# Own order of steps for the last batch's body in two attentions, and an earlier place for the scaling

### What does this kernel compute?

```python
x = x + attn_a(layernorm(x), ...)   # x: (8, 512, 128)
x = x + ffn(layernorm(x), Wr, Wg, Wu, Wd)
x = x + attn_b(layernorm(x), ...)
x = x + ffn(layernorm(x), Wr, Wg, Wu, Wd)

def ffn(x, Wr, Wg, Wu, Wd):
    scores = softmax(xt @ Wr.T)
    k_scores, k_ids = top_k(scores, 2)
    ...
    h = relu(g) * u                 # per expert
    out = combine of h @ Wd by the normalised scores
```

### Which lines change?

Both attentions get a second list, ORDER_END, that the body of the last batch takes in place of ORDER. In the first attention it moves, among others, exp 4 ahead of pv 1, pv 3 with sums 1 and recip 1 ahead of route 2, and r_norm, choose 0 and choose 1 backwards. In the second attention fin 0 stands ahead of exp 0, pv 1 directly behind pv 0, and scale 0 ahead of r_norm 0. There, too, the step scale 0 (reciprocal of the sums and multiply) of a batch now belongs to the body that makes its sums (m = b, at the end of ORDER) and no longer to the next one (m = r = b - 1).

```diff
--- before.py
+++ after.py
@@ -371,13 +371,21 @@
                              ("exp", 6), ("bcast", 0), ("scale", 0), ("max", 4), ("exp", 7), ("route", 2), ("scatter", 0),
                              ("max", 5), ("pv", 3), ("sums", 1), ("scatter", 1), ("max", 6), ("scatter", 2), ("max", 7),
                              ("recip", 1), ("scatter", 3), ("max_t", 0), ("free", 0))
+                    ORDER_END = (("rows", 1), ("exp", 0), ("exp", 1), ("bcast", 1), ("scale", 1), ("exp", 2), ("fin", 0), ("pv", 0),
+                                 ("stats", 1), ("exp", 3), ("exp", 4), ("pv", 1), ("sums", 0), ("r_norm", 0), ("exp", 5),
+                                 ("route", 0), ("recip", 0), ("rows", 0), ("route", 1), ("pv", 2), ("exp", 6), ("choose", 0),
+                                 ("bcast", 0), ("scale", 0), ("exp", 7), ("choose", 1), ("pv", 3), ("sums", 1), ("recip", 1),
+                                 ("route", 2), ("scatter", 0), ("scatter", 1), ("scatter", 2), ("scatter", 3), ("free", 0))
                 else:
-                    ORDER = (("add", 0), ("stats", 0), ("norm", 0), ("prep", 0), ("exp", 0), ("scale", 0),
+                    ORDER = (("add", 0), ("stats", 0), ("norm", 0), ("prep", 0), ("exp", 0),
                              ("add", 1), ("prep", 1), ("prep", 2), ("fin", 0), ("exp", 1), ("prep", 3), ("prep", 4),
                              ("v", 0), ("stack", 0), ("pv", 0), ("stats", 1), ("r_norm", 0), ("pv", 1), ("norm", 1),
                              ("route", 0), ("route", 1), ("choose", 0), ("choose", 1), ("max", 0), ("route", 2),
                              ("max", 1), ("scatter", 0), ("scatter", 1), ("scatter", 2), ("scatter", 3), ("free", 0),
-                             ("max_t", 0))
+                             ("max_t", 0), ("scale", 0))
+                    ORDER_END = (("fin", 0), ("exp", 0), ("exp", 1), ("pv", 0), ("pv", 1), ("stats", 1), ("scale", 0), ("r_norm", 0),
+                                 ("route", 0), ("route", 1), ("choose", 0), ("choose", 1), ("route", 2), ("scatter", 0),
+                                 ("scatter", 1), ("scatter", 2), ("scatter", 3), ("free", 0))
                 if A:
                     FILL = {("prep", 0): 4, ("exp", 0): 6, ("bcast", 1): 7, ("v", 0): 4, ("pv", 1): 6, ("route", 0): 2,
                             ("route", 1): 3, ("pv", 2): 3, ("bcast", 0): 2, ("route", 2): 4, ("max", 5): 3, ("pv", 3): 2,
@@ -400,9 +408,9 @@
                         if what in ("sums", "recip"):
                             return START <= part <= END
                         if what in ("scale", "rows", "bcast"):
-                            return part >= MID if h == YC - 1 else START <= part <= END
+                            return part >= MID if A and h == YC - 1 else START <= part <= END
                         return (part <= LATE if what in NEXT else START <= part <= END if what in NOW else part >= MID)
-                    return [s for s in ORDER if takes_part(s)]
+                    return [s for s in (ORDER_END if part == END else ORDER) if takes_part(s)]
 
                 RAW = (("prep", 0), ("stack", 0), ("max", 3))
                 OWN = ("v", "max_t")
@@ -753,7 +761,7 @@
                             dve.wait_ge(y_ready, YC * m + h + 1)
                             dve.sem_inc(m_free, 1)
                         elif what == "scale":
-                            m = r
+                            m = b
                             dve.wait_ge(y_free, H * m + H // YC * (h + 1))
                             dve.reciprocal(y_sum[:, h, :], y_sum[:, h, :]).then_inc(recip, 1)
                             dve.wait_ge(recip, YC * m + h + 1)
```

### What did one profiled run look like?

How to read it: one execution, slowest core, us unless ns; L and a number is a source line. 1 busy time by engine, 2 the same in 40 slices (tenths; PEclk the granted TensorE clock), 3 DMA queues, 4 the chain that set the end, 5 groups by cost and what they waited for, 6 DMA issues and landing times. The chain is left out here.

```text
span 1351.4 us, 24670 instructions
## 1 busy us (share of the span) xinstructions
PE 1120.1 (83%) x7498; PEld 882.5 (65%) x7498; DVE 799.9 (59%) x2543; ACT 446.9 (33%) x1009; POOL 420.6 (31%) x530
## 2 busy tenths in 40 slices
PE   1789999999998449999973889888898429999990
PEld 1466676666666339999962666776667328999880
DVE  2645675675573346666646456666556446666665
ACT  0043433344333125555530221122212005555550
POOL 0032424434432223333331124332433222333330
PEclk9699999999998669999996999999989759999995
DMA  4233133123220011111113221322202011111116
GB/s 122 67 84 76 34 75 92 47 64 91 56 59 12 18 50 46 47 45 47 46 41 105 63 48 32 79 71 71 63 17 63 18 42 39 47 46 46 48 37 187
DMA packets 84667, 79.01 MB, mean 58 GB/s; under 512 B 17748, under 2 KB 62307, under 8 KB 84545
## 3 DMA queue, kind: packets, MB, share of 16 engines
q1 hardware_dynamic: 71680, 58.49, 17.9%
q0 software_dynamic: 8640, 16.87, 3.8%
q10 hardware_dynamic: 4224, 2.10, 0.5%
HBM read 28.57 MB, written 21.05 MB: 37 GB/s over the span
## 5 line engine op out<-in xcount | busy, mean ns | idle before, releaser
L1164 POOL DMA_INDIRECT by_token<-sb_y_out,sb_to_row x142 | 139.5, 982 | 300.4 <-DVE sb_y_out L1156 283.9
L480 PE MATMUL ps_yb<-sb_ident 128*128 128x128 f32 x896 | 121.6, 283 | 26.5 <-ACT sb_y_sum_b L651 21.8
L480 PEld LDWEIGHTS ps_yb<-sb_ident 128*128 128x128 f32 x896 | 107.9, 193 | 36.8 <-issue 21.5
L1141 DVE TENSOR_TENSOR sb_h_lo<-ps_eh,sb_h_hi 128x512 fp32r<-128x512 f32 x142 | 98.2, 692 | 52.1 <-ACT sb_h_hi L1124 52.1
L480 PE MATMUL ps_ya<-sb_ident 128*128 128x128 f32 x752 | 106.8, 288 | 9.4 <-DVE sb_q_lo_a L728 4.7
L1147 DVE SCALAR_TENSOR_TENSOR sb_h<-ps_eg,sb_up 128x512 f32<-128x512 f32 x142 | 98.2, 692 | 25.1 <-PE ps_eg L1103 7.2
L480 PEld LDWEIGHTS ps_ya<-sb_ident 128*128 128x128 f32 x752 | 95.5, 199 | 22.0 <-DVE sb_q_lo_a L728 10.9
L884 POOL DMA_INDIRECT gathered<-sb_rows_b,sb_at_row_b x64 | 62.5, 977 | 137.6 <-DVEq L825 120.5
L1110 PEld LDWEIGHTS ps_ey<-sb_w_down,sb_h_hi 128*128 128x128 f32 x568 | 87.7, 190 | 14.7 <-issue 3.3
L1091 PE MATMUL ps_eh<-sb_ident,sb_h 128*128 128x128 f32 x568 | 93.5, 288 | 2.9 <-DVE sb_h L1147 2.9
L1110 PE MATMUL ps_ey<-sb_w_down,sb_h_hi 128*128 x568 | 91.8, 284 | 2.7 <-DVE sb_y_out L1156 2.7
(11 more groups left out here) (316 smaller groups left out, 2576.9 us busy)
## 6 DMA issues: line engine op xcount, KB each, us to landing
sb_xg<-gathered SPq DMA_DIRECT2D x142, 64.5 KB, 1.8
sb_q_stack_a<-sb_q_hi_a SPq DMA_DIRECT2D x64, 128.0 KB, 2.4
sb_w_raw_a<-in_w_ffn SPq DMA_DIRECT2D x24, 256.0 KB, 2.8
sb_q_stack_a<-sb_q_lo_a SPq DMA_DIRECT2D x32, 128.0 KB, 2.4
sb_parts_b<-by_token SPq DMA_DIRECT2D x16, 256.0 KB, 3.5
sb_q_stack_b<-sb_q_hi_b SPq DMA_DIRECT2D x32, 128.0 KB, 2.3
sb_q_stack_b<-sb_q_lo_b SPq DMA_DIRECT2D x32, 128.0 KB, 2.4
sb_parts_out<-by_token SPq DMA_DIRECT2D x16, 256.0 KB, 4.8
```

Source lines behind the costliest of these rows:

```text
L480: pe.matmul(ps_y[:, 0:P], ident[:], ident[:], start=True, stop=True, skip_group_check=True)
L1141: dve.tensor_tensor(h_lo[:, k, :], ps_h[:], h_hi[:, k, :].bitcast(F32), ALU.subtract).then_inc(hl_done, 1)
L1164: pool.indirect_dma_start(by_token, bass.IndirectOffsetOnAxis(ap=to_row[:, k:k + 1], axis=0), y[:, k, :], None, bounds_check=2 * TOKENS - ...
```

### How fast was the old version?

| | |
|---|---|
| median of 3 runs | 1347.11 us (1346.26 to 1355.77) |
| profiled execution, its time and its span | 1353.16 us, 1351.4 us |
| TensorE matmul busy | 1120.1 us (83%) |
| VectorE busy | 799.9 us (59%) |
| ScalarE busy | 446.9 us (33%) |
| GpSimd busy | 420.6 us (31%) |
| mean granted clock of TensorE | 0.917 |
| last body and AFTER of the first attention | about 406 to 475 us of the span |
| last body and AFTER of the second attention | about 1036 to 1091 us |

### Did it help?

New time over old: 1.0093, so slower.

| | time before | time after | ratio, 95% interval |
|---|---|---|---|
| whole change | 1354.06 us, median of 6 | 1367.15 us, median of 6 (1364.65 to 1368.78) | 1.0093 [1.0061, 1.0125] |

The kernel is slower by 0.9%, 12.6 us [8.3, 16.9] by the ratio. The profiled execution took 1368.47 us, its span is 1366.7 us (1351.4 before). The kernel before itself came out at 1354.06 us over six runs, where the three first ones had a median of 1347.11 us; the prediction started from the latter.

The account below looks back on a forecast made before the run. In the last body and the one behind it, a chain of waits was taken to set the time, not TensorE's work. Sum: 1347.1 + 10.5 (second attention) - 1.5 (first attention) = 1356 us, range 1348 to 1362.

Parts of the forecast that it names:

- fin's place: Second attention, last body: exp 0 follows fin, so pv 0 and pv 1 come about 2.5 us later.
- the half clock: Second attention, last body: if some 3.5 us of TensorE idle halves the clock, exp 0 and exp 1 lose 4 us.
- the scaling's place: Second attention, last body: batch 6's routing waits for 4.1 us of scaling and 1.3 us of normalising, 4 us more.
- a gain of 1.5 us in the first attention: First attention, last body: route 2 leaves pv 3's front, exp 4 fills a wait; last sums about 1.5 us earlier.
- The starting value: Time of the kernel before from which the forecast was counted: 1347.1 us.
- Outside the last batch nothing moves: Other bodies: no engine's work moves, since the second attention's scaling keeps the same place in VectorE's queue.
- It is paid in full, since the scatters hid the scaling: Second attention's end: scaling was hidden under batch 6's scatters (12.3 us), so later routing costs 2.5 + 4 + 4, about 10 us.

### Why was the prediction wrong?

**Outcome and cause.** Forecast were 1356 us, 9 us more than before; measured were 1367.15 us, slower by 12.6 us [8.3, 16.9]. The direction held, and so did the mechanism in the second attention; the sizes did not, and the range (1348 to 1362 us) missed. Three terms of the sum were off, each shown below: fin's place (2.5 us forecast, 4.0 measured at the next scores), the half clock (4 us forecast, 5.5 and 7.9 in two traces) and the scaling's place (4 us forecast, 6.2 measured); a fourth, a gain of 1.5 us in the first attention, did not come. The starting value was too low besides.

The main cause of the loss lies in the last body of the second attention. With its new order alone the kernel was slower by a ratio of 1.0112 [1.0032, 1.0192]; with the first attention's new order alone by 1.0014 [0.9985, 1.0042], which can't be told from nothing. Two moves make it: fin (the output projection of batch 6) ahead of exp 0 (the first scores of batch 7), and the scaling of batch 7 ahead of the routing of batch 6. They add up: putting fin behind exp 0 again shortens the stretch from VectorE's write of the last batch's row maxima to the first row of the experts by 8.7 us, putting the scaling behind the routing again by 6.3 us, of 15.6 us that the second attention's new order alone lost in its trace. In time, the first left a ratio of 1.0019 [0.998, 1.0058], the second 1.0063 [1.0034, 1.0093].

**"Outside the last batch nothing moves": right.** The bodies in the middle of the second attention take 41.4 us apiece before and after (from one copy of the transposed input to the next), with an occasional 43 or 44.8 in either trace.

**"fin ahead of exp 0 delays the sums of batch 7 by 2.5 us": the first step that failed.** The order alone delays exp 1, the second scores, by 4.0 us, from 5.70 to 9.72 us behind the maxima; that was measured with 19 more matmuls of the identity ahead of fin, which keep TensorE busy and at full clock up to there. The 4.0 us are exp 0 (3.35 us) and its own three fills, matmuls of the identity (0.6 us), which the estimate left out. It also took a microsecond off for a mask that GpSimd starts late, behind the scatters of batch 5; pv 0, the first product with v, had waited only 0.48 us for that mask. What happens is plain in the queue: the scores of exp 0 had all their inputs at the maxima, ran in TensorE's time of waiting for the scaling, and now stand behind fin, which needs the scaling. The Trainium skill, PSUM — Partial Sum Buffer, section Engine vs sequencer instructions, says that matmuls start and complete in program order. The trace agrees: exp 0 starts 7.80 us behind the maxima instead of 0.73, though nothing that it reads came later.

**"TensorE's idle ahead of fin halves its clock, and that costs 4 us": too small, and the idle is only part of the reason.** After the change TensorE idled 4.18 us ahead of fin; the granted clock went from 0.96 to 0.50 (1.2 GHz) and stayed there until 1060 us, through exp 0, exp 1 and pv 0. The sums came 11.9 us later in that trace: at most 4.0 by the order, the other 7.9 or more by the clock. With the second attention's new order alone the clock rose for a while and the sums came 9.5 us later, so this part was 5.5 us or more there. It differs from trace to trace. The forecast took half clock for exp 0 and exp 1 only; fin (1.07 us before, 2.05 after), pv 0 (2.42 and 3.99) and the fills ran at it as well. With the gap filled by 19 matmuls of the identity the sums still came 6.3 us later than before, 2.3 of them by a clock that fell with TensorE busy; the filled gap gave back 3.4 us of the stretch and no more. Nor does the row on which the step rested repeat: the 1.75 us of idle in the first attention were followed by 0.50 before the change, and the same idle (1.74 us, the same queue) by 1.00 after it.

**"The scaling ahead of the routing costs 4 us": the other term that was too small.** It cost 6.2 us, and nearly the same in all five traces that have it (16.9 to 17.2 us from ScalarE's last copy of the sums to the row numbers of batch 6, the end of its routing; 10.99 before, and 10.98 with the scaling put back). 4.2 us of it are the later start of the transposes with which the routing begins, as forecast. The 2 us that were left out are the clock again: TensorE idles 4.07 us while VectorE scales and normalises, so the transposes take 1.09 us instead of 0.60 and the router's matmuls are as slow, and the way from them to the row numbers is 11.1 us instead of 9.1. With the scaling put back, and so without that idle, the transposes take 0.60 us again.

**"It is paid in full, since the scatters hid the scaling": right.** From the row numbers of batch 6 to the norm of the last batch, which waits for GpSimd's eight scatters, it is 12.4 to 12.5 us in all eight traces, whatever VectorE has to do in it. Before, the scaling of 4.1 us lay in this time at no cost; the place it left stayed empty, and VectorE's wait for GpSimd grew from 0.88 to 6.64 us. A part that is only hidden gives nothing back when it is moved, and costs its whole length where it is put.

**"The first attention gains 1.5 us": failed.** With only its new list changed, the kernel took 1.9 us more [-2.0, 5.7]. Its last sums come hardly earlier. Counted from the scaling of the batch before, their reciprocal is 32.4 us away with the new list (415.86 to 448.22) and 32.7 with the old one (417.05 to 449.79). What route 2 leaves free ahead of pv 3 is mostly lost at pv 1, which now stands behind exp 4: the first sums' reciprocal comes 16.7 us behind the same mark (432.57) instead of 15.6 (432.69). Even the 0.3 us are the clock's: fin took 2.83 us in the trace before and 2.02 with the new list; in two traces with the old list and a fin of 2.02 us the last reciprocal comes 31.7 and 31.9 us behind the mark, earlier than with the new one. And the scatters, which start some 6 us later by that mark, now end just in time: the norm waits 0.44 us for them.

**The starting value.** 7 of the 11 us between the forecast and the measured time are none of these, and no fault of the mechanism: the prediction was counted from 1347.11 us, while the kernel before had a median of 1354.06 us in six runs and of 1354.31 in 25. Its first three runs already spread from 1346 to 1356 us, and the range made too little room for it. The rest is the terms above. As differences, 12.6 us stand against 9, and 9 us on top of 1354.06 are 1363, still under the 1364.65 us of the fastest run after the change. The trace of the whole change shows more for the second attention, 18.0 against 10.5 forecast, and that with it alone 15.6. Part of that gap is known: in these two traces the experts behind the stretch took 3.0 and 3.7 us less than in the trace before, with a granted clock of 0.77 instead of 0.50 in their first 10 us. Why they did is not shown.

**What stays open.** Why the granted clock falls in a stretch in which TensorE never idles, and why it stays up behind one and the same idle in one execution and not in another. With 19 matmuls of the identity in the gap it was 1.00 through them, fin and exp 0, and then 0.71 and 0.50 for 6 us. Without knowing it, the clock's share in the loss can be measured but not forecast.

### What carries over to other kernels?

A chain of waits has places in which work is free. Before moving a step, ask what its old place hides under (here scatters of 12.4 us) and which engine will idle at its new one; count the step in full there, and add the half-clock work of TensorE behind any idle that it makes, as a range: here that part was 5.5 us in one trace and 7.9 in another.

In a list from which every in-order queue takes its part, a step with a late input holds up all that stands behind it. Keep ahead of it whatever is ready, as exp 0 was.

Where a kernel's runs spread by 10 us, take a difference of stretches between two marks common to both traces, and forecast the time from the middle of that spread. Look at the granted clock on both sides of each mark: the same seven matmuls of the identity, at the same place in the queue, took 3.19 us in one trace and 1.73 in another.

### What was not expected of the hardware?

The granted clock fell with TensorE busy all the time. In the run with only the first attention changed, the second attention has the order of before, and its last body still shows:

```profile
1037.40:1042.40 5.00, 4.90 (x25) 0.97 0.13 41
1042.40:1044.90 2.50, 2.50 (x12) 0.50 0.20 59
```

The trace of the kernel before has 1.00 in the same place. It cost 0.8 us there (70.81 us from the last batch's row maxima to the experts instead of 70.01): exp 1 started 0.9 us later and the last sums came 0.8 us later. The Trainium skill, TensorE: Matmul & The Clock Gate, section Why this matters for your kernels, advises against long idle gaps between bursts of matmuls, so that the throughput does not drop. By that rule 19 matmuls of the identity in the 4.18 us ahead of fin should have held the clock up to the sums; they held it for about 11 us and gave back 3.4 us of the stretch, no more.
